# The first outer feed-forward on 512 tokens at once, with h1 and h2 added up key by key and the outputs last

### Which function is being tuned?

```python
x = x + 0.5 * ffn(layernorm(x))
x = x + attn(layernorm(x), ...)      # rms norm, rope, causal softmax, inner feed-forward
x = x + 0.5 * ffn(layernorm(x))

def ffn(x):                          # x: 8 x 512 x 128; weights ternary, 128 x 512 and 512 x 512
    h = silu(x @ w1.T * w1_s) * (x @ w2.T * w2_s)
    h = gelu(h @ h1.T * h1_s)        # 512 -> 512
    h = gelu(h @ h2.T * h2_s)        # 512 -> 512
    return h @ w3.T * w3_s           # 512 -> 128
```

### Which lines change?

A new class does the first feed-forward. In the gate only chunk 0 is still cut in two halves; chunks 1 to 3 are 512 wide. h1 and h2 take 512 tokens at once: key 0 into all four output chunks, then key 1 into all four, then for each output chunk the keys 2 and 3. Both transposes stand ahead of the first gate matmul. Both outputs follow all of h2. The ring of the gate has 4 banks instead of 5, and g and hf get buffers for all four chunks.

```diff
+class WideFfn:
+    def pe_gate_whole(self, pe, kind, unit, w, xTw):
+        c, cols = self.units[unit]
+        width = cols.stop - cols.start
+        bank = self.ring.pe_take(pe, (kind, unit), width).rearrange("p (j s) -> p j s", s=SH)
+        pe.matmul(bank, w[:, c * P:(c + 1) * P], xTw[:, cols.start // SH:cols.stop // SH], start=True,
+                  stop=True).then_inc(self.ring.filled, 1)
+    def act_silu(self, act, unit, scale):
+        c, cols = self.units[unit]
+        self.ring.wait_filled(act, ("a", unit))
+        act.activation(self.g[:, c, cols], self.ring.bank(("a", unit), cols.stop - cols.start), ACT.Silu,
+                       scale=scale[:, c:c + 1]).then_inc(self.ring.read["act"], 1)
+    def dve_gate(self, dve, unit, scale):
+        c, cols = self.units[unit]
+        self.ring.wait_read(dve, ("a", unit))
+        self.ring.wait_filled(dve, ("u", unit))
+        self.nc.vector.scalar_tensor_tensor(self.hf[:, c, cols], self.ring.bank(("u", unit), cols.stop - cols.start),
+                                            scale[:, c:c + 1], self.g[:, c, cols], ALU.mult,
+                                            ALU.mult).then_inc(self.ring.read["dve"], 1)
+    def act_gate_hi(self, act, unit):
+        c, cols = self.units[unit]
+        self.ring.wait_read(act, ("u", unit))
+        act.activation(self.H[:, 0, c, HI, cols], self.hf[:, c, cols], ACT.Copy).then_inc(self.hi.sem, 1)
+    def gate_lo(self, engine, unit_engine, unit):
+        c, cols = self.units[unit]
+        self.hi.wait(engine, unit)
+        unit_engine.tensor_tensor(self.H[:, 0, c, LO, cols], self.hf[:, c, cols],
+                                  self.H[:, 0, c, HI, cols].bitcast(F32), ALU.subtract).then_inc(self.lo_of(unit).sem, 1)
+    def pe_h1(self, pe, chunks, made, cols, w, raw, inexact, first=False, ends=False):
+        take = self.ring.pe_take if first else lambda _, name: self.ring.bank(name)
+        banks = {c: take(pe, ("h1", c)) for c in chunks}
+        def products(weights, read):
+            for k, units in made.items():
+                for unit in units:
+                    self.lo_of(unit).wait(pe, unit)
+                for c in chunks:
+                    for dp in (HI, LO):
+                        last = pe.matmul(banks[c][:, cols], weights[:, k, c * P:(c + 1) * P], read(self.H[:, 0, k, dp, cols]),
+                                         start=(first and k == min(made) and dp == HI),
+                                         stop=(ends and k == max(made) and dp == LO))
+                    if ends and k == max(made):
+                        last.then_inc(self.ring.filled, 1)
+        with pe.If(inexact != 0):
+            products(raw, lambda moving: moving.bitcast(F32))
+        with pe.Else():
+            products(w, lambda moving: moving)
+    def act_h1(self, act, c, scale):
+        bank = self.ring.bank(("h1", c))
+        self.ring.wait_filled(act, ("h1", c))
+        act.activation(self.H[:, 1, c, HI], bank, ACT.Gelu, scale=scale[:, c:c + 1]).then_inc(self.hi.sem, 1)
+        act.activation(self.g[:, c], bank, ACT.Gelu, scale=scale[:, c:c + 1]).then_inc(self.ring.read["act"], 1)
+    def dve_h1(self, dve, c):
+        self.ring.wait_read(dve, ("h1", c))
+        self.nc.vector.tensor_tensor(self.H[:, 1, c, LO], self.g[:, c], self.H[:, 1, c, HI].bitcast(F32),
+                                     ALU.subtract).then_inc(self.dve_lo.sem, 1)
+    def pe_h2(self, pe, chunks, ks, w, raw, inexact, first=False, ends=False):
+        take = self.ring.pe_take if first else lambda _, name: self.ring.bank(name)
+        banks = {c: take(pe, ("h2", c)) for c in chunks}
+        def products(weights, read):
+            for k in ks:
+                self.dve_lo.wait(pe, ("h1", k))
+                for c in chunks:
+                    for dp in (HI, LO):
+                        last = pe.matmul(banks[c], weights[:, k, c * P:(c + 1) * P], read(self.H[:, 1, k, dp]),
+                                         start=(first and k == ks[0] and dp == HI),
+                                         stop=(ends and k == ks[-1] and dp == LO))
+                    if ends and k == ks[-1]:
+                        last.then_inc(self.ring.filled, 1)
+        with pe.If(inexact != 0):
+            products(raw, lambda moving: moving.bitcast(F32))
+        with pe.Else():
+            products(w, lambda moving: moving)
+    def act_h2(self, act, c, scale):
+        self.ring.wait_filled(act, ("h2", c))
+        act.activation(self.hy[:, c], self.ring.bank(("h2", c)), ACT.Gelu,
+                       scale=scale[:, c:c + 1]).then_inc(self.ring.read["act"], 1)
+    def pe_out(self, pe, j, w):
+        bank = self.ring.pe_take(pe, ("y", j), SH)
+        for k in range(KC):
+            self.ring.wait_read(pe, ("h2", k))
+            for i in range(NTH):
+                at = j * SH + i * P
+                last = pe.matmul(bank[:, i * P:(i + 1) * P], self.hy[:, k, at:at + P], w[:, k, :],
+                                 start=(k == 0 and i == 0), stop=(k == KC - 1 and i == NTH - 1))
+        last.then_inc(self.ring.filled, 1)
+FRONT, BACK, BOTH = slice(0, SH), slice(SH, S), slice(0, S)
+FIRST_UNITS = {"0f": (0, FRONT), "0b": (0, BACK), "1": (1, BOTH), "2": (2, BOTH), "3": (3, BOTH)}
...
+def gate_uses(units, banks):
+    return [((kind, unit), {"a": "act", "u": "dve"}[kind], next(banks)) for unit in units for kind in "au"]
...
-    ring = cycle([0, 1, 2, 3, 4])
-    uses = [(("xT", "a", 0), "act_xT", 5)] + gated_uses("a", 0, range(XT_AFTER), ring) + [(("xT", "a", 1), "dve", 6)]
-    uses += gated_uses("a", 0, range(XT_AFTER, KC), ring) + gated_uses("a", 1, range(KC), ring)
-    for layer, j in (("h1", 0), ("h1", 1), ("h2", 0)):
-        uses += hidden_uses(layer, j, range(KC), ring)
-    uses += hidden_uses("h2", 1, range(Y_AFTER), ring) + [(("y", 0), "dve", 5)]
-    return uses + hidden_uses("h2", 1, range(Y_AFTER, KC), ring) + [(("y", 1), "dve", 6)]
+    ring = cycle([0, 1, 2, 3])
+    uses = [(("xT", "a", 0), "act_xT", 5), (("xT", "a", 1), "dve", 6)] + gate_uses(FIRST_UNITS, ring)
+    uses += [(("h1", c), "act", bank) for c, bank in enumerate((4, 5, 6, 2))]
+    uses += [(("h2", c), "act", bank) for c, bank in enumerate((0, 1, 3, 4))]
+    return uses + [(("y", 0), "dve", 5), (("y", 1), "dve", 6)]
 
 
...
-                A.wait_filled(sp, ("h1", 0, 2))
+                A.wait_filled(sp, ("h1", 0))
...
-                A.wait_filled(sp, ("h1", 1, 0))
+                A.wait_filled(sp, ("h1", 2))
...
-                A.wait_filled(sp, ("h1", 1, 3))
+                A.wait_filled(sp, ("h1", 3))
...
                 weights_hi(pool, "h1a", g.tensor_copy, pool_hi)
-                f1.pool_gated(pool, 0, [0])
+                for unit in ("0f", "0b"):
+                    f1w.gate_lo(pool, g, unit)
                 weights_hi(pool, "h1b", g.tensor_copy, pool_hi)
-                f1.pool_gated(pool, 0, range(1, KC))
-                f1.pool_gated(pool, 1)
+                for unit in ("1", "2"):
+                    f1w.gate_lo(pool, g, unit)
...
-                f1.act_gated(act, 0, scales[:, 0])
-                f1.act_gated(act, 1, scales[:, 0], {KC - 1: lambda: act_table(act, ACT.Gelu)})
+                for units in (("0f", "0b"), ("1",), ("2",), ("3",)):
+                    for unit in units:
+                        f1w.act_silu(act, unit, scales[:, 0])
+                    for unit in units:
+                        f1w.act_gate_hi(act, unit)
+                act_table(act, ACT.Gelu)
                 act_low_halves(act, "h2b")
-                for j in range(HALVES):
-                    for c in range(KC):
-                        f1.act_h1(act, j, c, scales[:, 2])
-                for j in range(HALVES):
-                    for c in range(KC):
-                        f1.act_h2(act, j, c, scales[:, 3])
+                for c in range(KC):
+                    f1w.act_h1(act, c, scales[:, 2])
+                for c in range(KC):
+                    f1w.act_h2(act, c, scales[:, 3])
...
+                f1.dve_xT_whole(dve, 1)
+                f1w.dve_gate(dve, "0f", scales[:, 1])
                 dve_low_halves(dve, "h1a")
-                for j in range(HALVES):
-                    for c in range(KC):
-                        f1.dve_gated(dve, j, c, scales[:, 1])
-                        if (j, c) == (0, XT_AFTER - 1):
-                            f1.dve_xT_whole(dve, 1)
-                        if (j, c) == (0, 1):
-                            dve_low_halves(dve, "h1b")
-                        if (j, c) == (1, 0):
-                            dve_flag(dve, "h1")
-                    if j == 0:
-                        f1.dve_gated_lo(dve, j, 3)
+                f1w.dve_gate(dve, "0b", scales[:, 1])
+                f1w.dve_gate(dve, "1", scales[:, 1])
+                dve_low_halves(dve, "h1b")
+                f1w.dve_gate(dve, "2", scales[:, 1])
+                dve_flag(dve, "h1")
```

(110 more changed lines are left out.)

### Where does the old version spend its time?

How to read it: one execution, slowest core, us unless ns; L and a number is a source line. 1 busy time by engine, 2 the same in 40 slices (tenths; PEclk the granted TensorE clock), 3 DMA queues, 4 the chain that set the end, 5 groups by cost and what they waited for, 6 DMA issues and landing times.

```text
span 147.4 us, 3256 instructions; the slowest of 8 cores (146.0 to 147.4 us)
## 1 busy us (share of the span) xinstructions
PE 132.0 (90%) x920; PEld 98.5 (67%) x920; DVE 82.2 (56%) x207; ACT 88.6 (60%) x196; POOL 36.1 (24%) x66
## 2 busy tenths in 40 slices
PE   4899799999869789999999999797699988999992
PEld 1268598999625465667557555445399755999992
DVE  1638568563577669989848911023564767453011
ACT  4027699642565599488728859673352258997520
POOL 6326530000473900013305114230300123300000
PEclk9999999999999999999999999999999999999999
DMA  3967106311000000000000000000000000000002
GB/s 89 206 210 242 40 7 158 117 46 46 29 0 2 0 4 2 0 0 0 7 0 0 0 4 0 0 4 0 0 2 4 0 0 7 0 4 4 4 0 71
DMA packets 2612, 4.84 MB, mean 33 GB/s; under 512 B 672, under 2 KB 1056, under 8 KB 2592
## 3 DMA queue, kind: packets, MB, share of 16 engines
q1 hardware_dynamic: 2448, 4.56, 10.9%
q10 hardware_dynamic: 144, 0.01, 0.1%
HBM read 4.30 MB, written 0.26 MB: 31 GB/s over the span
## 4 chain that ended last, share of the span: by engine, by line
PE 74%; DVE 8%; issue 7%; ACT 7%; DMA 2%; POOL 0%; DVEq 0%; ACTq 0%; POOLq 0%
PE psum L407 19%; PE psum L874 9%; PE psum L441 8%; PE psum L834 6%; PE psum L908 6%; PE psum L305 5%; PE psum L296 4%; PE psum L807 3%; PE psum L836 2%; ACT wide L819 2%; DMA x<-in_x 2%; PE psum L245 2%; PE psum L321 2%; PE psum L716 2%; PE psum L757 1%
## 5 line engine op out<-in xcount | busy, mean ns | idle before, releaser
L407 PE MATMUL psum<-wide,h 128*128 128x256 f32 x256 | 32.0, 285 | 0.8 <-issue 0.5
L407 PEld LDWEIGHTS psum<-wide,h 128*128 128x128 f32 x256 | 31.0, 191 | 1.6 <-issue 1.6
L843 DVE TENSOR_REDUCE neg_max<-psum 128x1 f32<-128x384 f32 (+3 forms) x44 | 25.7, 637 | 4.8 <-PE psum L836 4.3
L885 ACT ACTIVATE place<-psum 128x512 f32<-128x512 f32 x40 | 22.3, 616 | 9.8 <-PE psum L874 9.5
L896 POOL TENSOR_SCALAR_AFFINE_SELECT place<-place 128x512 f32<-128x512 f32 x16 | 10.0, 635 | 35.6 <-ACT place L885 35.6
L834 PE MATMUL psum<-wide,qT 128*128 128x512 f32 (+1 forms) x44 | 18.0, 427 | 0.7 <-ACT qT L813 0.4
L874 PE MATMUL psum<-qT,wide 128*128 128x384 f32 (+2 forms) x64 | 17.9, 355 | 0.5 <-ACT place L885 0.2
L716 PE MATMUL psum<-zero 128*128 128x512 bf16 x44 | 14.1, 448 | 1.9 <-DVE ones L1141 1.9
L177 POOL TENSOR_TENSOR ln_factor<-ln_base,exponent 128x2 f32<-128x2 f32 x8 | 5.5, 693 | 31.9 <-DVE ln_base L157 31.6
L431 ACT ACTIVATE hy<-psum,scales 128x256 f32<-128x256 f32 x16 | 7.6, 476 | 9.2 <-PE psum L407 8.9
L874 PEld LDWEIGHTS psum<-qT,wide 128*128 128x128 f32 x64 | 10.3, 192 | 3.4 <-issue 3.1
(11 more groups left out here) (112 smaller groups left out, 208.4 us busy)
## 6 DMA issues: line engine op xcount, KB each, us to landing
raw_h<-in_ffn_h SPq DMA_DIRECT2D x4, 512.0 KB, 5.3
raw_w<-in_ffn_w SPq DMA_DIRECT2D x2, 256.0 KB, 3.9
place<-in_attn_w SPq DMA_DIRECT2D x2, 256.0 KB, 3.4
x<-in_x SPq DMA_DIRECT2D x1, 256.0 KB, 3.0
w<-in_ffn_w SPq DMA_DIRECT2D x1, 256.0 KB, 2.7
wa<-in_attn_qkvo SPq DMA_DIRECT2D x1, 256.0 KB, 3.2
iw<-in_attn_w SPq DMA_DIRECT2D x1, 256.0 KB, 2.6
out_x<-x SPq DMA_DIRECT2D x2, 128.0 KB, 1.7
```

The costliest lines, as they stand in the source:

```text
L407: last = pe.matmul(bank, w[:, k, cols], self.b.H[:, j, src, k, dp], start=(k == 0 and dp == HI), stop=(k == KC - 1 and dp == LO))
L843: v.tensor_reduce(neg_max[:, c % 2, i, r0:r0 + n], seen, AX_X, ALU.max, negate=True).then_inc(X.read["dve"], 1)
L885: act.activation(PT[:, c % 2, u], psum[:, score_bank(n), :], ACT.Exp, scale=SCALE).then_inc(exps, 1)
```

### What were the times without the change?

| | us |
|---|---|
| time, median of 3 runs | 149.69 (149.51 to 150.01) |
| span of the profiled core | 147.4 |
| spans of the 8 cores | 146.0 to 147.4 |
| TensorE matmul busy | 132.0 (90%) |
| ScalarE busy | 88.6 (60%) |
| VectorE busy | 82.2 (56%) |
| GpSimd busy | 36.1 (24%) |
| matmuls of h1 and h2, both outer feed-forwards (L407, 256 of them) | 32.0 |

### What happened to the run time?

Slower: a run takes 1.8% more time than it did.

The kernel takes 152.32 us (151.90 to 153.04) where the kernel before took 149.60 us in the same comparison (149.40 to 150.01): a ratio of 1.0179, with a 95% interval of 1.0152 to 1.0206. It is 2.7 us slower; 148.4 us was forecast.

The account below looks back on a forecast made before the run. TensorE was taken to bound this stage. Output 0 would end at 31.6 + 0.2 + 2.0 = 33.8 us instead of 35.1, moving the rest 1.3 us earlier: 149.7 - 1.3 = 148.4 us, range 147.4 to 149.7.

Parts of the forecast that it names:

- 128 narrow matmuls become 64 wide ones and the waits in h1 and h2 go: TensorE's h1, h2 and outputs: matmuls fall from 15.9 to 14.1 us, 1.8 us less; waits of about 0.9 us mostly go.
- h1 needs only chunk 0 and starts 0.8 us earlier: Start of h1: behind the last gate matmul at about 17.3 us, 0.8 us earlier than at 18.09.
- A quarter of h2 no longer covers the way to attention: From output 0 to attention's first transpose: TensorE now has only output 1 and waits about 1.6 us.
- All that follows only moves: After output 0 (33.8 instead of 35.1 us): the 3.4 us behind it stay, everything later moves 1.3 us earlier.
- The strongest way to slower: ScalarE's wider chain starts 1.4 us late, TensorE loses about 0.8 us, exposed 1.6 us unpaid: 150.6 us; slower 0.11.

### Why was the prediction wrong?

The measured time is 152.3 us, 2.7 us more than before; 148.4 us was forecast, 1.3 us less. **The main cause of the measured outcome is that output 0 comes behind all of h2.** Before, the last quarter of h2 ran on TensorE while VectorE and GpSimd took output 0 through the addition and the layer norm to attention. With nothing else changed, moving the outputs behind h2 took the old kernel from 149.5 to 152.4 us: output 0 came 1.9 us later after h1, and the idle time that this opened brought a fall of TensorE's clock. What the wide layers saved, 1.6 us, did not pay for it. With the clock held up in that idle time it took 150.8 us. Putting h2 and output 0 back by halves in the changed kernel took that from 152.3 to 150.5 us; in the traces 0.6 us of this came from the clock, which no longer fell, 0.3 us from the earlier output 0, and 0.5 us from a stretch ahead of it that was not changed.

The forecast had the uncovered quarter in its sum. It failed in three other terms: an early start of h1 that did not come, a saving in the layers that was sized too large, and a fall of the clock that it did not have at all.

- **128 narrow matmuls become 64 wide ones and the waits in h1 and h2 go, worth 1.8 + 0.9 us.** Right in direction, too large. From the first matmul of h1 to the first of output 0, with all of h2 ahead of it in both, it is 16.88 us in the old form and 15.29 us in the wide form (cores whose clock did not fall in h1): 1.6 us. A wide matmul costs 7.42 / 32 = 0.23 us in h2 and 5.72 / 24 = 0.24 us in h1, not 0.22 us. The Trainium skill, in "TensorE: Matmul & The Clock Gate", section "Back-to-back issue gap", gives an isolated 512-column matmul at full clock 518 cycles, which is 0.216 us at 2.4 GHz; by these rows the layers paid a little more than that.
- **h1 needs only chunk 0 and starts 0.8 us earlier.** This step failed, and in the profiled execution it is the largest miss, 1.6 us. h1 started no earlier: it was 0.8 us later in the mean of the profiled execution (13.96 instead of 13.17 us behind the statistics of x), and 0.2 us later on average over three executions with each gate. h1 needs not only its data but also the flag (whether the rounded weights of h1 are exact), which TensorE loads and branches on. The change put VectorE's check of h1 behind the product of chunk 1 and the flag behind that of chunk 2; both are 512 wide now (0.75 us each), and the check takes 1.21 us. The start of h1 keeps its distance to the flag: 1.60 to 1.67 us from the end of VectorE's write to the first matmul of h1, on every core of all five kernels with the new gate, and 1.88 to 1.90 us on every core of the three with the old gate, where the gate matmuls of a whole chunk stood between the load and the branch. On the profiled core the flag was there at 17.58 us and h1 started at 19.20 us, with 1.32 us of that idle. With the check and the flag earlier the idle time was gone, h1 started 2.0 us earlier in the mean, and the kernel took 150.1 us. The Trainium skill, in "DMA: Bandwidth & Descriptors", section "Latency and other measured facts", gives such a register load from a tensor a floor of about 0.6 us. The traces here have no row of the load itself, and 1.6 us from flag to matmul agrees with that floor as a part.
- **A quarter of h2 no longer covers the way to attention.** The mechanism and the 1.6 us of idle time before the transpose were right (1.66 us), and so were the 5.5 us from output 0 to it. In the sum, however, it had to be outweighed by an early h1 and by cheaper matmuls than there were. The cost is the whole quarter of h2, 1.92 us (16.88 - 14.96), since the stretch behind output 0 keeps its length but for 0.1 us.
- **All that follows only moves.** This failed too. The granted clock fell to 1.2 GHz, half of full speed, behind the idle 1.66 us on six of eight cores (on a seventh it fell within h1), and the stretch from the transpose to the maxima grew from 13.29 to 14.21 us in the mean. Six clock-keeping matmuls in the idle time held the clock at 1.00 everywhere, with 13.66 us. The Trainium skill's page "TensorE: Matmul & The Clock Gate", section "What's actually happening", has the array run at 1.2 or 2.4 GHz by how busy it has been recently. The traces agree on the two levels: from 41 to 44 us the mean granted clock was 0.50 on one core, 0.54 to 0.64 on five and 1.00 on two. The forecast had no term for such a fall. The remaining 0.37 us (13.66 over 13.29) stays open; nearly all of it stands before GpSimd's last low part of q (idle 0.58 instead of 0.24 us on cores with full clock), and what delays that wasn't tried.
- **The strongest way to slower was given as 150.6 us**, with ScalarE's chain a chunk late and 0.8 us for flags and weight loads. ScalarE was not what held the stage: TensorE's matmuls of h1 and h2 ran with hardly a gap once h1 had begun. That the flag could delay h1 was thus touched, but only as a supplement to this rival. ScalarE comes into play once the flag is early: then TensorE waits for its check of h2 amid h1, and from h1 to output 0 it takes 16.05 instead of 15.29 us, so that 0.8 us of the 2.0 us are given back, 0.5 us of them at this wait.

In the mean over the cores: +0.8 us to h1 (0.5 us of it from four cores that were slower from their first matmuls on, which did not recur in two further executions of the same gate); +1.9 us for output 0 behind h2, -1.6 us for wide layers and +0.2 us for a core whose clock fell within h1; +0.9 us from the transpose to the maxima; -0.1 us to the transpose. That is the 2.1 us of the traces. With the flag early and the clock kept the changed kernel took 149.6 us, as much as the old one (149.5 us): what the wide layers and the early h1 give is then just what the uncovered way to attention takes.

### What carries over to other kernels?

When a half's result starts a chain on other engines, the matmuls that stand behind it in TensorE's order are its cover; count what a reordering takes from that cover before counting what fewer, wider matmuls save. List everything that the first instruction of an advanced stage waits for, flags and register loads included, and place their producers anew: widening the work ahead of them in an in-order queue delays them. And look at each new idle stretch of TensorE of one or two microseconds for what the clock does behind it.

### What did the runs show of the hardware?

Idle stretches of the same length end in either clock. In the changed kernel the 1.66 us before the transpose is the same on every core, and the clock fell behind it on six of eight; in the old kernel with the outputs last it fell on four of eight. An idle 1.32 us before h1 did it too, on one core of eight, and again on one of eight with h2 by halves, but on none of eight in a third kernel with the same idle time. These are the windows of the changed kernel on core 2 and then on core 3, both from the start of h1, with the same 1.3 us of idle time before:

```profile
17.80:21.80 4.00, 4.00 (x11) 3.14 (x12) 2.46 (x4) 3.16 (x5) 0.97 (x3) 0.57 0.03 6
```

```profile
17.90:21.90 4.00, 3.93 (x17) 3.30 (x18) 2.52 (x4) 3.16 (x5) 1.03 (x3) 1.00 0.03 6
```

The same 24 matmuls of h1 took 7.33 us on core 2 and 5.72 us on core 3. So the fall at h1 cost 1.6 us on a single core, and the metric is the slowest core.
